# The start of a recurrent kernel: order of the loads, splitting gate by gate, conditions added last, first step without products

### What is the reference?

```
x = x + L0(cond, x); x = x + L1(x, cond); x = x + L2(x, cond, cond); x = x + L3(x, cond)

L0: vz, vr, vh = cond @ C_z + b_z, cond @ C_r + b_r, cond @ C + b
    xz, xr, xh = seq @ W_z, seq @ W_r, seq @ W
    h = 0
    for each of 256 steps:
        z = sigmoid(xz_t + h @ U_z + vz)
        r = sigmoid(xr_t + h @ U_r + vr)
        hh = tanh(xh_t + (r * h) @ U + vh)
        h = (1 - z) * h + z * hh
L1: gates from matrix products, log-space cumulative sums (no recurrent product)
L2: a recurrence of 256 steps with h @ Wr;  L3: 4 experts and a shared network
```

### What does the change do?

SyncE now sends C first, then the two first chunks of x, W0, U0, the rest of x's first part and the two first stage units. The condition, the bias and the identity go out on ScalarE's queue. The halves of W0 and U0 are made gate by gate, each with a signal. TensorE starts each bank with the input products and adds the conditions behind them. Step 0 has no products with the state, and the addition of the conditions gives its signals; the wait for U0 stands before step 1.

```diff
         def _(sp):
+            sp.dma_start(stage_c0, c0).then_inc(in_small, 16)
+            sp.dma_start(X[:, :, 0:2 * CC], xT[:, :, 0:2 * CC]).then_inc(in_first, 16)
             sp.dma_start(stage_w0, w0).then_inc(in_w0, 16)
-            for i in range(N_LOADS):
+            sp.dma_start(stage_u0, u0).then_inc(in_u0, 16)
+            sp.dma_start(X[:, :, 2 * CC:NT], xT[:, :, 2 * CC:NT]).then_inc(in_x[0], 16)
+            for n in range(N_STAGE):
+                sp.dma_start(stage[:, n, :], split[:, n * UNIT:(n + 1) * UNIT]).then_inc(staged[n], 16)
+            for i in range(1, N_LOADS):
                 cols = slice(i * NT, (i + 1) * NT)
                 sp.dma_start(X[:, :, cols], xT[:, :, cols]).then_inc(in_x[i], 16)
-                if i == 0:
-                    sp.dma_start(stage_c0, c0).then_inc(in_small, 16)
-                    for dst, src in ((cond[:, :, :], condT), (b0s[:, :], b0), (I[:, :], ident)):
-                        sp.dma_start(dst, src).then_inc(in_small, 16)
-                    sp.dma_start(stage_u0, u0).then_inc(in_u0, 16)
...
                     h16 = hs16[:, :, 1]
-                    pe.wait_ge(h_hi_ready, t + 1)
-                    gate_products(R, U0h, U0l, h16, 0, "hi")
...
+                    begun = c == 0 and u == 0
+                    if c == 0 and u == 1:
+                        pe.wait_ge(u0_ready, 3)
+                    if not begun:
+                        pe.wait_ge(h_hi_ready, t + 1)
+                        gate_products(R, U0h, U0l, h16, 0, "hi")
...
-            pe.wait_ge(w0_ready, 1)
             pe.wait_ge(x0_ready, 1)
+            for g in range(3):
+                pe.wait_ge(w0_ready, g + 1)
+                for m in range(K):
+                    project0(0, g, m, start=m == 0)
             pe.wait_ge(v_ready, 1)
-            for g in range(3):
-                condition0(0, g)
-                for m in range(K):
-                    project0(0, g, m)
-            pe.wait_ge(u0_ready, 1)
+            for g, signal in enumerate((r_psum, z_psum, hh_psum)):
+                condition0(0, g, start=False).then_inc(signal, 1)
...
         def _(act):
+            for dst, src in ((cond[:, :, :], condT), (b0s[:, :], b0), (I[:, :], ident)):
+                act.dma_start(dst, src).then_inc(in_small, 16)
             nc.scalar.preload_act_table(ACT.Sigmoid)
 
             act.wait_ge(in_w0, 16)
-            nc.scalar.activation(flat4(W0h), stage_w0, ACT.Identity, scale=SPLIT_SCALE).then_inc(w0_hi, 1)
+            for g in range(3):
+                nc.scalar.activation(per_gate(flat4(W0h), g), per_gate(stage_w0, g), ACT.Identity, scale=SPLIT_SCALE)\
+                    .then_inc(w0_hi, 1)
...
+            def low_parts(lo, hi, full, hi_ready, ready):
+
+                for g in range(3):
+                    dve.wait_ge(hi_ready, g + 1)
+                    nc.vector.scalar_tensor_tensor(per_gate(flat4(lo), g), per_gate(full, g), SPLIT_SCALE,
+                                                   per_gate(flat4(hi), g), ALU.mult, ALU.subtract).then_inc(ready, 1)
+
+            dve.wait_ge(in_w0, 16)
+            low_parts(W0l, W0h, stage_w0, w0_hi, w0_ready)
             dve.wait_ge(v_psum, 1)
...
             dve.wait_ge(in_u0, 16)
-            dve.wait_ge(u0_hi, 1)
-            nc.vector.scalar_tensor_tensor(flat4(U0l), stage_u0, SPLIT_SCALE, flat4(U0h), ALU.mult, ALU.subtract)\
-                .then_inc(u0_ready, 1)
+            low_parts(U0l, U0h, stage_u0, u0_hi, u0_ready)
```

More of the change, by code:

```diff
@@ L178, in build @@
         in_w0, in_u0, in_small, in_late = sem("in_w0"), sem("in_u0"), sem("in_small"), sem("in_late")
-        in_eb2 = sem("in_eb2")
+        in_eb2, in_first = sem("in_eb2"), sem("in_first")
         in_x = [sem(f"in_x{i}") for i in range(N_LOADS)]
@@ L220, in build @@
         stage_c0 = pre[:, 2 * 3 * K * D:3 * 3 * K * D].rearrange("p (g k n) -> p g k n", g=3, k=K)
+        per_gate = lambda w, g: w[:, g * K * D:(g + 1) * K * D]
         def piece(n):
@@ L256, in _ @@
                 sp.dma_start(dst, src).then_inc(in_late, 16)
-            for n in range(N_UNITS):
-                if n >= N_STAGE:
-                    sp.wait_ge(stage_free, 3 * (n - N_STAGE + 1))
+            for n in range(N_STAGE, N_UNITS):
+                sp.wait_ge(stage_free, 3 * (n - N_STAGE + 1))
                 m = min(UNIT, W1_PIECES * PIECE + SPLIT - n * UNIT)
@@ L373, in _, with condition0, project0 @@
             last.then_inc(v_psum, 1)
-            def condition0(c, g):
+            def condition0(c, g, start=True):
                 for h in range(2):
                     v = v0_parts[:, h:h + 1, g * K * B:(g + 1) * K * B]
[L379 to L384, removed]
+                    last = nc.tensor.matmul(bank[2 * g + c % 2][:, 0:CC * K].rearrange("p (t n) -> p t n", t=CH), I64[:, :],
+                                            v.broadcast_to([P, CH, K * B]), start=start and h == 0, stop=False,
+                                            skip_group_check=True)
+                return last
+            def project0(c, g, m, start=False):
+                project(RZH[c % 2][g][:, :, m, :], W0h[:, g], W0l[:, g], m, x_parts[:, c % 2], start=start)
             def project1(n, psum=P1 * K * 2):
@@ L397, in chunk0 @@
                     h16 = hs16[:, :, 1]
-                    pe.wait_ge(h_hi_ready, t + 1)
-                    gate_products(R, U0h, U0l, h16, 0, "hi")
[L400 to L403, removed]
+                    begun = c == 0 and u == 0
[4 more added lines that the diff above has]
+                        gate_products(R, U0h, U0l, h16, 0, "hi")
+                        pe.wait_ge(h_lo_ready, t + 1)
+                        gate_products(R, U0h, U0l, hl_, 0, "lo").then_inc(r_psum, 1)
+                        gate_products(Z, U0h, U0l, h16, 1, "hi")
+                        gate_products(Z, U0h, U0l, hl_, 1, "lo").then_inc(z_psum, 1)
                     ahead = c < T // CH - 1
@@ L406, in chunk0 @@
                         project0(c + 1, (u - 1) // K, (u - 1) % K)
[L407 to L410, removed]
+                    if not begun:
+                        pe.wait_ge(rh_hi_ready, t + 1)
+                        gate_products(H, U0h, U0l, rhh, 2, "hi")
+                        pe.wait_ge(rh_lo_ready, t + 1)
+                        gate_products(H, U0h, U0l, rhl, 2, "lo").then_inc(hh_psum, 1)
                     if ahead and u < 2:
@@ L563, in _ @@
             act.wait_ge(in_u0, 16)
-            nc.scalar.activation(flat4(U0h), stage_u0, ACT.Identity, scale=SPLIT_SCALE).then_inc(u0_hi, 1)
+            for g in range(3):
+                nc.scalar.activation(per_gate(flat4(U0h), g), per_gate(stage_u0, g), ACT.Identity, scale=SPLIT_SCALE)\
+                    .then_inc(u0_hi, 1)
             def gate1(n, psum=P1 * K * 2):
@@ L724, in _ @@
             nc.vector.memset(hl_, 0.0).then_inc(h_lo_ready, 1)
[L725 to L728, removed]
             def x0_hi(t, c):
@@ L735, in x0_lo @@
                                                ALU.subtract)
-            dve.wait_ge(in_x[0], 16)
+            dve.wait_ge(in_first, 16)
             then_wait(x0_hi(0, 0))
```

### What does the profiler show before the change?

How to read it: one execution, slowest core, us unless ns; L and a number is a source line. 1 busy time by engine, 2 the same in 40 slices (tenths; PEclk the granted TensorE clock), 3 DMA queues, 4 the chain that set the end, 5 groups by cost and what they waited for, 6 DMA issues and landing times.

```text
span 1244.1 us, 59127 instructions
## 1 busy us (share of the span) xinstructions
PE 1109.2 (89%) x24226; PEld 1000.5 (80%) x24226; DVE 1000.5 (80%) x5063; ACT 621.4 (50%) x3070; POOL 29.2 (2%) x44
## 2 busy tenths in 40 slices
PE   5888888898889888886479999999999999999975
PEld 5777777787778777775479888999898899999964
DVE  4688888888888888888878888878888877777788
ACT  3444444444444444444356666666666666666631
POOL 0000000000000000000000000000000000000035
PEclk9999999999999999999999999999999999999988
DMA  5100000000000000000000000000000000000002
GB/s 188 28 24 17 25 25 25 13 25 25 25 13 25 25 25 13 25 23 23 2 2 4 3 3 3 3 3 4 3 3 3 3 3 3 3 3 3 3 10 60
DMA packets 10081, 22.48 MB, mean 18 GB/s; under 512 B 1976, under 2 KB 4160, under 8 KB 9920
## 3 DMA queue, kind: packets, MB, share of 16 engines
q1 hardware_dynamic: 9920, 20.22, 5.6%
HBM read 18.12 MB, written 2.10 MB: 16 GB/s over the span
## 4 chain that ended last, share of the span: by engine, by line
PE 76%; DVE 15%; ACT 4%; issue 4%; DMA 1%; SPq 0%; DVEq 0%; ACTq 0%
PE bank L334 24%; PE bank L493 15%; PE bank L502 14%; PE bank L312 9%; PE bank L463 6%; PE bank L457 6%; DVE hs L758 4%; ACT pre L614 4%; DVE X L1165 1%; DVE pre L769 1%; DVE rh_hi L875 1%; DVE X L953 1%; PE bank L379 1%; DVE X L891 1%; DVE pre L758 1%
## 5 line engine op out<-in xcount | busy, mean ns | idle before, releaser
L502 PE MATMUL bank<-Sh,early 128*128 128x256 f16 x1136 | 234.0, 276 | 15.6 <-DVE early L1040 15.6
L493 PE MATMUL bank<-early,Sh 128*128 128x128 f16 x2272 | 236.4, 221 | 4.3 <-DVE early L983 4.3
L334 PE MATMUL bank<-hs,early 128*128 128x8 f16 x4096 | 186.8, 169 | 54.1 <-DVE hs L758 51.3
L334 PEld LDWEIGHTS bank<-hs,early 128*128 128x128 f16 x4096 | 148.9, 105 | 94.5 <-DVE hs L758 90.2
L493 PE MATMUL bank<-early,Sl 128*128 128x128 f16 x1136 | 206.8, 221 | 0.0
L493 PEld LDWEIGHTS bank<-early,Sh 128*128 128x128 f16 x2272 | 184.3, 99 | 6.5 <-DVE early L983 6.1
L683 ACT ACTIVATE early<-bank,eb1s 128x128 f32<-128x128 f32 x568 | 171.0, 357 | 33.7 <-DVE early L1040 19.1
L457 PE MATMUL bank<-h_parts,Sl 128*128 128x8 f16 x3072 | 152.3, 167 | 20.3 <-DVE h_parts L1019 19.7
L457 PEld LDWEIGHTS bank<-h_parts,Sl 128*128 128x128 f16 x3072 | 119.0, 97 | 50.9 <-DVE h_parts L1019 37.1
L502 PE MATMUL bank<-Sl,early 128*128 128x256 f16 x568 | 156.4, 275 | 0.0
L655 ACT ACTIVATE stage<-fg_sum 128x32 f32<-128x32 f32 x256 | 59.5, 233 | 164.2 <-DVE fg_sum L1003 164.0
(11 more groups left out here) (151 smaller groups left out, 2357.2 us busy)
## 6 DMA issues: line engine op xcount, KB each, us to landing
stage<-in_split SPq DMA_DIRECT2D x32, 384.0 KB, 3.2
X<-in_xT SPq DMA_DIRECT2D x4, 512.0 KB, 8.5
out<-rows_last SPq DMA_DIRECT2D x16, 128.0 KB, 2.4
pre<-in_w SPq DMA_DIRECT2D x1, 768.0 KB, 4.3
pre<-in_c SPq DMA_DIRECT2D x1, 768.0 KB, 6.7
pre<-in_u SPq DMA_DIRECT2D x1, 768.0 KB, 7.4
early<-in_eb SPq DMA_DIRECT2D x1, 640.0 KB, 3.7
stage<-in_split SPq DMA_DIRECT2D x1, 256.0 KB, 3.2
```

The lines of the kernel that those rows point to most:

```text
L334: last = nc.tensor.matmul(psum[:, m, :], w[:, gate, k, m * P:(m + 1) * P], a[:, k * B:(k + 1) * B], start=False, stop=False, skip_group_ch ...
L493: last = nc.tensor.matmul(out_, w[:, m, cols], x[:, h, k, :], start=k == 0 and n == 0, stop=k == K - 1 and n == 2)
L502: last = nc.tensor.matmul(acc, part[:, t % 2, j, :], w[:, m, f * D:(f + 1) * D], start=f == 0 and n == 0, stop=False, skip_group_check=True)
```

### How long did it take before?

| what | value |
|---|---|
| time, median of 3 runs | 1245.21 us (1243.91 to 1245.81) |
| profiled execution | 1246.16 us, span 1244.1 us |
| mean granted TensorE clock | 0.993 of full speed |
| busy share of the span | PE 89%, weight load 80%, DVE 80%, ACT 50% |
| chain that ended last, by engine | PE 76%, DVE 15%, ACT 4%, issue 4%, DMA 1% |

### Did it help?

The kernel needs nearly the same time, 0.49% less.

The changed kernel takes 1239.03 us (median of 6 runs, 1237.43 to 1239.89) against 1244.68 us of before in the same comparison: ratio 0.9951, 95% interval 0.9938 to 0.9964, so 5.65 us shorter and faster by more than 0.2%. That is more than the medians differ by, so the two traces are compared by their starts, and not by their ends.

A forecast was written before the change was run, and what follows sets the result against it. The prediction took the kernel, where changed, to be bound by a chain starting with the loads. Gains of 4.3 us (earlier condition products) and 1.9 us (shorter work behind them) made 6.2 us, giving 1239.0 us, between 1236.5 and 1242.0.

The forecast's parts named there:

- The two sources of the gain: Start of the kernel: condition products end 4.3 us earlier, and the work from them to the second step shrinks by 1.9 us.
- an earlier second step would reach the end nearly whole: First recurrence: each step hangs on the one before in unchanged code, so the second step's gain should reach the end.
- The coupling that the prediction named as the strongest way to a loss: First recurrence: its 256 steps, unchanged in text, become 0.04 us longer each, costing 10 us and giving 1249 us.
- The gain at these products, put at 4.3 us: TensorE's condition products: all four transfers land by 5.6 us, so the products end at 10.9 instead of 15.25 us.
- The work behind the condition products: From the condition products to the second step: 3.6 us instead of 5.5, the second step at about 14.4; 1.9 us gained.
- the forecast one: Path to the second step: input products end at 12.9 us, three condition additions of about 0.3 us, tanh, scan.
- VectorE's work on U0 as the risk: VectorE before step 0: U0's low halves, 1.75 us, end at about 13.5; a late U0 would eat some gain.

### Why was the prediction right?

The forecast was 1239.0 us, 6.2 us off the time before; measured were 1239.03 us and 5.65 us. The two sources of the gain were named rightly. That the times agree to 0.03 us is luck: the forecast gain was 0.55 us too large, and the kernel before came out 0.53 us shorter in this comparison than in the one that the forecast started from (1244.68 against 1245.21 us).

**The main cause.** The kernel is faster because the second step of the first recurrence begins 5.63 us earlier in the profiled execution (15.09 instead of 20.72 us), and every later step hangs on the one before. Two things bring that. The condition matrix is the first transfer, so the condition products start 3.61 us earlier (6.34 instead of 9.95 us). And the work from the end of these products to the second step shrank from 5.47 to 3.45 us, 2.02 us. Runs show both: the changed kernel with the old load order took 1242.44 us, 3.0 us below the kernel before in the same comparison; the old kernel with the new load order alone took 1242.86 us, 2.55 us below. The two make 5.5 us, against 5.65 us for the whole change. Which part is the larger is not settled: the traces of before and after say the loads, and the intervals of the two runs (1.6 to 4.0 and 1.4 to 3.7 us) overlap.

**That an earlier second step would reach the end nearly whole** held, to about a microsecond: 5.63 us at the second step, 5.65 us in the medians. That they agree more closely than that is chance. In the two profiled executions the lead grows on to 8.5 us by the end, 1.3 us of it nearly evenly over the first recurrence (561.7 us from the first to the last step before, 560.4 after). Its instructions there are the same, no wait explains it, and executions of the variants took 560.5 to 561.3 us. From the second step to the end of the span it took 1223.4 us before, 1220.5 after and 1221.4 to 1222.2 in the four variants; I count it as the difference between single executions. The coupling that the prediction named as the strongest way to a loss, each of the 256 steps 0.04 us longer, did not show.

**The condition products were put 0.7 us too early.** They wait for four transfers, the condition matrix and three small ones (condition, bias, identity). I let all four land by 5.6 us and the products gain 4.3 us. The condition matrix did land at 5.3 us, but the third of the small transfers on ScalarE's queue was the last: it landed 4.6 us after its issue in the profiled execution, and 5.7, 6.3 and 5.8 us in those of three variants that share this queue. Their products began at 7.4 to 8.0 us. With the identity moved to the front of that queue, it was the bias, 3 KB, that came last, so the identity's size was not the reason. The gain at these products, put at 4.3 us, is the term of the sum that was mis-sized: it was 3.61 us in the profiled execution, and 2.0 to 2.6 us by the starts of those variants. Their products were let in by the same transfers, so a typical execution of the changed kernel may start late too; that was not measured. From 5 to 10 us the core's DMA engines were busy all the time (share 1.03, 377 GB/s), so the large transfers on the other queue may be what delays the third small one; no run took them away.

The Trainium skill, in "DMA: Bandwidth & Descriptors", section "Queues, rings and completion order", says that the increment of a semaphore lands only after every earlier write of that DMA engine, across its queues. A late signal of a 3 KB transfer agrees with that; no run here shows that it is the reason.

**The work behind the condition products** was put at 3.6 us and took 3.45, so the 1.9 us of that term measured 2.02. Of it, 1.20 us are the products with the zero state: with these put back, the second step came 4.65 us after the condition products. The other 0.8 us fit the new order on TensorE: in that run the products of step 0 began 2.57 us after the condition products, against 3.38 us before, where TensorE stood 0.9 us until VectorE had split the conditions, a time that the input products now fill. No run has that order alone, nor the splitting gate by gate.

The size was nearly right, but the path was not quite the forecast one, and two errors in it partly cancel. The forecast went through TensorE's three additions of the conditions, at 0.3 us each, to the tanh and the scan of the state. The additions were shorter: ScalarE's three gates began 0.21 us apart, at 13.81, 14.02 and 14.23 us. But from the tanh to the second step it took 0.86 us (14.23 to 15.09), and not the 0.50 us of before (20.22 to 20.72):

```profile
20.22 0.19 ACT L614 ACTIVATE pre<-bank 128x16 f32<-128x16 f32 x1 [0.55 <-PE bank L334]
...
20.44 0.23 DVE L758 TENSOR_TENSOR_SCAN hs<-pre 128x32 f16<-128x32 f32 x1 [0.49 <-ACT pre L614]
```

VectorE comes to the scan late, at 14.72 us, because it first makes the low halves of U0, the recurrent matrix, and then, from 14.06 to 14.52 us, still makes the halves of the reset gate times the state for step 0, which no product reads any more. No run leaves these out. I had named VectorE's work on U0 as the risk, and the chain does go through it: 1.89 us, to 14.15 us and not 13.5, later mainly because the condition products were. It cost almost nothing: VectorE began step 0 at 14.06 us, and the first gate, which it needs, had ended at 13.99 (the records of its neighbouring operations overlap by some 0.1 us). U0 itself was not late; ScalarE had its high halves done at 12.0 us, before VectorE came to the low ones at 12.26.

**What stays open** is why the third transfer is late and by how much in a typical execution, and whether the two parts add exactly: the old kernel with the new loads alone met both limits at once (VectorE free at 12.80 us, products done at 12.69), and its result fits either.

### What carries over to other kernels?

In a kernel whose body is a chain of steps, find the first instruction of that chain and follow it back through the loads: a microsecond there was about a microsecond of the total here, however small the start is in the shares. Send first what the longest product before the chain needs, and look at the landing of every transfer behind the wait, the smallest too: with the identity moved to the front, a 3 KB bias in third place of its queue landed at 7.45 us, 2 us behind a 768 KB matrix. Leave out products with a known zero: here they were worth 1.20 us of the start, and without them TensorE waits for the recurrent matrix one step later. Look then at what other engines still prepare for them.

### What did the runs show of the hardware?

The recorded granted clock of TensorE did not go with the time. In the profiled execution of the changed kernel it stood at 0.50 (1.2 GHz) through the first recurrence; in those of the kernel before and of the old kernel with the new loads alone it stood at 1.00 (2.4 GHz) there. It fell between 15 and 20 us, behind 5 us in which TensorE was busy for 4.62, and was back at 1.00 by 640 us, in a stretch in which its busy share rose from half to nearly all. The stretch from 100 to 200 us, before and after (us, busy time of PE, PEld, DVE, ACT and POOL with instructions, granted clock, DMA share, GB/s):

```profile
100.00:200.00 100.00, 88.16 (x2073) 77.89 (x2074) 84.09 (x472) 43.05 (x204) 0.00 (x0) 1.00 0.09 24
```

```profile
100.00:200.00 100.00, 88.36 (x2075) 78.22 (x2075) 84.30 (x472) 43.37 (x205) 0.00 (x0) 0.50 0.09 24
```

TensorE ran as many products in as much time, and the median product of 64 columns took 242 ns in both. The changed kernel's runs with a mean recorded clock of 0.745 or 0.746 took 1237.43, 1237.45 and 1239.06 us, those at 0.994 took 1239.00, 1239.06 and 1239.89 us: the lower record was not slower. From the first to the last step of the first recurrence the two profiled executions recorded at 0.50 (the changed kernel, and the same with the old load order) took 560.4 and 560.5 us, the four at 1.00 took 561.1 to 561.7. Why the record differs where the products don't is not shown.
